# Head products turned by a plain product with a part of the identity, in a decoder layer's two attention stages

**Trace summary.** The page is one execution under the profiler, slowest core; times in us unless marked ns, Lnnn a source line. Parts: engine busy times, 40 slices in busy tenths (PEclk is TensorE's granted clock), DMA queues, the critical chain, the costliest instruction groups (busy, mean ns, idle before and its releaser), DMA issues.

```text
span 1770.6 us, 23472 instructions
## 1 busy us (share of the span) xinstructions
PE 1534.5 (87%) x6690; PEld 667.9 (38%) x6690; DVE 1023.4 (58%) x1993; ACT 881.3 (50%) x1157; POOL 492.9 (28%) x881
## 2 busy tenths in 40 slices
PE   2369999989898989967888999999989688999999
PEld 1112232323233333313333434334333355576766
DVE  4148878777878778766766777777665200112120
ACT  0147767776776777733545565565656100122221
POOL 4412415060606053334353343633610000000000
PEclk9779999999999999978999999999999999999999
DMA  4133130303131222042333333333330356300000
GB/s 151 38 88 86 29 78 29 78 29 77 43 63 59 51 79 60 23 122 75 93 103 101 90 97 96 104 100 102 82 83 16 86 139 156 81 18 18 18 18 24
DMA packets 99827, 127.58 MB, mean 72 GB/s; under 512 B 9334, under 2 KB 85814, under 8 KB 98454
## 3 DMA queue, kind: packets, MB, share of 16 engines
q1 hardware_dynamic: 95260, 117.36, 24.6%
q10 hardware_dynamic: 4480, 9.18, 2.1%
HBM read 91.46 MB, written 35.05 MB: 71 GB/s over the span
## 4 chain that ended last, share of the span: by engine, by line
PE 64%; DVE 14%; issue 8%; ACT 5%; DMA 5%; SPq 3%; POOL 2%; ACTq 0%; DVEq 0%; POOLq 0%
PE psum L605 9%; PE psum L734 6%; PE psum L915 6%; PE psum L906 6%; PE psum L708 5%; PE psum L720 4%; PE psum L698 3%; DVE SS L1433 3%; PE psum L576 3%; DVE mx L1564 3%; PE psum L685 3%; PE psum L595 3%; PE psum L618 3%; PE psum L856 3%; PE psum L588 2%
## 5 line engine op out<-in xcount | busy, mean ns | idle before, releaser
L1433 DVE SCALAR_TENSOR_TENSOR SS<-psum,cs,G 128x512 f32<-128x512 f32 x512 | 358.2, 745 | 159.0 <-ACT G L956 136.3
L1564 DVE TENSOR_REDUCE mx<-psum 128x1 f32<-128x512 f32 x480 | 313.0, 688 | 140.9 <-PE psum L708 137.3
L1036 ACT ACTIVATE PP<-psum 128x1024 f32<-128x1024 f32 x256 | 257.4, 1023 | 176.4 <-PE psum L720 169.3
L962 ACT ACTIVATE PP<-SS 128x1024 f32<-128x1024 f32 x256 | 269.6, 1053 | 33.7 <-DVE SS L1433 31.7
L605 PE MATMUL psum<-PP,v 128*64 128x512 f32 x1024 | 280.1, 626 | 4.9 <-ACT PP L962 4.8
L956 ACT ACTIVATE G<-psum,cs 128x512 f32<-128x512 f32 x256 | 175.8, 687 | 160.9 <-PE psum L595 149.2
L708 PE MATMUL psum<-heads 96*128 96x512 bf16 x480 | 173.0, 390 | 16.9 <-DVE mx L1564 13.0
L720 PE MATMUL psum<-heads 99*128 99x512 bf16 x508 | 155.5, 389 | 16.9 <-issue 16.2
L734 PE MATMUL psum<-PP,vx 128*32 128x512 f32 x1024 | 141.3, 622 | 4.7 <-ACT PP L1036 4.7
L1111 ACT ACTIVATE heads<-psum 128x512 f32<-128x512 f32 x64 | 38.2, 597 | 160.5 <-PE psum L906 160.5
L708 PEld LDWEIGHTS psum<-heads 96*128 96x128 bf16 x480 | 46.9, 98 | 186.7 <-DVE mx L1564 141.4
(11 more groups left out here) (197 smaller groups left out, 1932.0 us busy)
## 6 DMA issues: line engine op xcount, KB each, us to landing
scr_xk<-part SPq DMA_DIRECT2D x96, 128.0 KB
heads<-scr_xk SPq DMA_DIRECT2D x32, 384.0 KB, 4.2
sq<-scr_n SPq DMA_DIRECT2D x32, 256.0 KB
heads<-scr_q SPq DMA_DIRECT2D x32, 256.0 KB, 6.2
heads<-scr_k SPq DMA_DIRECT2D x32, 256.0 KB, 7.0
v<-in_mask SPq DMA_DIRECT2D x8, 1024.0 KB, 5.0
scr_k<-part SPq DMA_DIRECT2D x48, 128.0 KB
scr_xq<-part SPq DMA_DIRECT2D x48, 128.0 KB
```

The lines of the kernel that those rows point to most:

```text
L962: nc.scalar.activation(PP[:, kb // 2, 2 * (kb % 2):2 * (kb % 2) + 2], SS[:, kb % 2], ACT.Exp).then_inc(exp_done, 1)
L1036: nc.scalar.activation(PP[:, kb % 2, 2 * p:2 * p + 2], psum[:, 2 * p:2 * p + 2], ACT.Exp, scale=float(XD) ** -0.5).then_inc(xexp_done, 1)
L1433: vec.scalar_tensor_tensor(SS[:, kb % 2, half], PAIR[kb % 2][half][:], cs[:, half, h:h + 1], G[:, kb % 2], ALU.mult, (ALU.add, ALU.subtrac ...
L1564: vec.tensor_reduce(mx[:, i % NB, 4 * g + i // NB:4 * g + i // NB + 1], MAXB[i % 2], AX.X, ALU.max, negate=True).then_inc(m_done, 1)
```

**Starting point.**

- median of 3 runs: 1771.14 us
- profiled execution, its own time: 1772.42 us
- its span in the trace: 1770.6 us
- mean granted clock of TensorE: 0.956
- PE (matmul) busy: 1534.5 us, 87%, 6690 instructions
- PEld (weight load) busy: 667.9 us, 38%, 6690 instructions
- DVE busy: 1023.4 us, 58%
- ACT busy: 881.3 us, 50%
- POOL busy: 492.9 us, 28%
- share of PE in the chain that ended last: 64% (DVE 14%, issue 8%, ACT 5%, DMA 5%)

**Reference program.**

```python
# self: per head, value width 32
L1, L2 = cos(q1, k1) * scale, cos(q2, k2) * scale
G = tanh(gain * (L1 - L2))
attn = softmax(L1 + G) - lambda_full * softmax(L2 - G)
y = rmsnorm(attn @ v) * subln * 0.5
x = x + y @ Wo.T + bo
# cross: 16 heads of width 16
x = x + concat(softmax(mask(Q @ K.T / 4)) @ V) @ w_o.T
# dense layer, weights composed of the 32 best of 64 primitives
x = x + gelu(x_norm @ W1) @ W2
```

**Change tried.** The block of `acc` stays the stationary operand. Instead of `transpose` with the whole 128 x 128 identity it is a `matmul` whose moving operand is the columns of the identity that are used: 2 x 33 = 66 in the self stage, 4 x 17 = 68 in the cross stage. The results lie closer together in the PSUM bank, and the VectorE instructions that read them have the new strides.

```diff
+NV, NX = VD + 1, XD + 1
...
                 elif kind == "head":
                     for t in range(NB):
-                        last = nc.tensor.transpose(o[:, t * P:(t + 1) * P], acc[:, i % 2, t * P:(t + 1) * P], ident)
+                        last = nc.tensor.matmul(o[:, t * 2 * NV:(t + 1) * 2 * NV], acc[:, i % 2, t * P:(t + 1) * P],
+                                                ident.rearrange("p (a c) -> p a c", a=2)[:, :, 0:NV], start=True, stop=True)
...
                 elif kind == "group":
                     for t in range(NB):
-                        last = nc.tensor.transpose(o[:, t * P:(t + 1) * P], acc[:, i, t * P:(t + 1) * P], ident)
+                        last = nc.tensor.matmul(o[:, t * 4 * NX:(t + 1) * 4 * NX], acc[:, i, t * P:(t + 1) * P],
+                                                ident.rearrange("p (a c) -> p a c", a=4)[:, :, 0:NX], start=True, stop=True)
...
             def finish_head(h, o, read, count, par, values_placed=False):
 
-                T = o.rearrange("p (t c) -> p t c", t=NB)
-                link(vec.reciprocal(rr[:, :, 0:2], T[:, :, VD::64]))
+                T = o[:, 0:NB * 2 * NV].rearrange("p (t c) -> p t c", t=NB)
+                link(vec.reciprocal(rr[:, :, 0:2], T[:, :, VD::NV]))
                 vec.tensor_tensor(t1[:], T[:, :, 0:VD], rr[:, :, 0:1].broadcast_to([P, NB, VD]), ALU.mult)
-                vec.scalar_tensor_tensor(t2[:], T[:, :, 64:64 + VD], nlam[:], rr[:, :, 1:2].broadcast_to([P, NB, VD]),
+                vec.scalar_tensor_tensor(t2[:], T[:, :, NV:NV + VD], nlam[:], rr[:, :, 1:2].broadcast_to([P, NB, VD]),
                                          ALU.mult, ALU.mult).then_inc(read, 1)
...
             def finish_group(g):
 
-                T = XJOB.rearrange("p (t j c) -> p t j c", t=NB, j=4)
+                T = XJOB[:, 0:NB * 4 * NX].rearrange("p (t j c) -> p t j c", t=NB, j=4)
```

**Effect.** New time over old: 1.0145, so slower.

| | before | after |
|---|---|---|
| median | 1771.86 us (4 runs) | 1796.01 us (4 runs, 1792.38 to 1803.55) |
| ratio | | 1.0145 (1.0101 to 1.0188) |
| profiled execution, its own time | 1772.42 us | 1794.92 us |
| its span | 1770.6 us | 1793.1 us |
| PE busy | 1534.5 us, 6690 instructions | 1574.0 us, 7074 instructions |

What follows compares the result with a forecast made beforehand. The prediction took TensorE to set the pace, with weight loads as the price. 0.5 us more for each of 64 heads and 32 groups makes 48 us; four fifths, 38 us, passed on gives 1809 us, range 1783 to 1837 us.

Steps and rivals of the forecast that it cites:

- TensorE sets the pace in both stages: Self and cross stage: TensorE products make the chain; four transpositions take 0.59 us a head, 0.62 us a cross group.
- a load of 128 columns of f32 costs 108 ns: Turning products: loads cost 0.84 ns a column, so 128 columns occupy the load path about 108 ns.
- a transposition costs 148 ns: Self stage before: four transpositions take 0.59 us, 148 ns each; a transposition's recorded load, 141 ns, is 49 ns shorter.
- a group would take 1.09 us: Turning job: middle between 0.86 us (loads back to back) and 1.32 us (load and matmul alternating), 0.5 us more.
- The sum of TensorE time: Both stages: 0.5 us more for each of 64 heads and 32 groups makes 48 us.
- I pass on four fifths: Both stages: TensorE's waits for VectorE or ScalarE, some tenth idle, absorb part of 48 us; 38 us reach the end.
- The way to the other side: Second loads hide behind matmuls: a group takes 8 x 57 ns = 0.46 us, 96 groups bring 12 us: 1759 us.
- VectorE's work unchanged: Readers of the turned block: VectorE reads the same element counts from PSUM at another stride, so its work stays.

**Why the prediction held in its mechanism and overshot in its size.**

The main cause of the loss is the weight loads. A transposition of a 128 x 128 f32 block is one load and one matmul. The plain f32 product that replaced it is recorded as two loads and two matmuls, and each of its loads still has all 128 columns of `acc`, whatever number of identity columns is streamed. The loads follow each other at 111 ns and pace the job. A transposition takes its turn as long, 109 ns, so what doubled is the number of turns: eight against four. In the chain a self job was 0.59 us with four transpositions, 1.04 us with the eight matmuls and 1.93 us with sixteen, that is about 0.15 us once and 0.11 us for each pair. By busy time TensorE spends 1.12 us against 0.67 us on a self head, 1.00 against 0.62 on a cross group, 41.2 us more over 64 heads and 32 groups. The time went from 1771.86 to 1796.01 us, ratio 1.0145 (1.0101 to 1.0188); measured again, 1.0133 (1.0106 to 1.0160).

Two runs isolate this. With the product kept plain but all 128 columns of the identity streamed, which saves nothing, the kernel took 1790.91 us, 1.0115 of before, with loads again 111 ns apart. With as many instructions and as few streamed columns as the change, but loads of 64 columns (half the queries left out), the loads were 58 ns apart and the kernel took 1773.38 us, 1.0009 (0.9993 to 1.0025) of before. The Trainium skill, "TensorE: Matmul & The Clock Gate", section "LDWEIGHTS (loading the stationary operand)", gives the number of columns divided by 1.2 as the ns of a load, which makes 107 for 128 and 53 for 64; the spacings of 111 and 58 ns are 4 to 5 ns above that. The Trainium skill, same page, section "Part 2: What happens when you issue a matmul", says that the next weights can be loaded while a matmul runs; the trace agrees, since 66 or 128 streamed columns hide behind the same loads.

Point by point:

- That TensorE sets the pace in both stages: held in the main. The prediction took it from 30 us of the chain in which nothing but TensorE stands; in the chain over the whole self stage of the kernel before, VectorE's additions hold 8.8%, ScalarE's exp 3.4% and time without a visible wait 9.6%. TensorE's busy time rose by 39.5 us and the span by 22.5 us, and 15.3 us of those lie between the first and the last turning job of the self stage, 5.2 us between those of the cross stage.
- That a load of 128 columns of f32 costs 108 ns, worked out from durations of loads of 32, 64 and 128 columns: held, 111 ns. The difference of durations between sizes gave it; the duration itself, 190 ns, is not what a load occupies.
- That a transposition costs 148 ns, a fourth of the job's 0.59 us, and that its load is 49 ns shorter: misread. Four transpositions are 4 x 109 ns and 0.15 us that a job takes once. The shorter record of the load, 141 against 192 ns, bought nothing: the starts follow at 109 and 112 ns.
- That a group would take 1.09 us, the middle between loads back to back (0.86 us) and load and matmul in turns (1.32 us): near the 1.04 us of a self job in the chain, but by luck. Load and matmul do not take turns: then 128 streamed columns instead of 66 would have cost some 0.4 us more a group, and they cost 0.04 us in the self and 0.07 us in the cross stage. The loads run back to back, 8 x 111 = 0.89 us, and the 0.15 us that come once stand beside them. The 0.59 us of before held these 0.15 us and the 0.86 us did not; going halfway to 1.32 us happened to put them back.
- The sum of TensorE time, predicted 48 us (0.5 us for each of 96 groups), was 41.2 us: 0.45 us for a self head and 0.39 us for a cross group. About half of the difference lies in each stage. Counted as four more loads a group at the predicted 108 ns, it would have come to 41.5 us.
- The step that failed in size is "I pass on four fifths". Of 41.2 us added 24 us reached the end in the first measurement, of 42.8 us 21.2 us in the second: 0.5 to 0.6. In the trace of the first measurement TensorE's waits for VectorE's additions and ScalarE's exp in the self stage fell from 11.6 to 3.0 us, and its idle time by 17.0 us in all (236.1 to 219.1 us). Four fifths was a judgement from a tenth of idle time and not worked out from rows. With the products made twice, a second dose of 87.6 us cost 92.0 us, and TensorE's idle time hardly fell further, from 218.4 to 216.8 us. So waits took a part of the first dose and almost nothing of the second. That a delay of TensorE shortens the waits that follow it until there are none left to shorten fits these numbers; no run shows it by itself. The 92.0 us are also a sum of unequal parts: the self stage grew by 66.0 us for 60.2 us added, the cross stage by 19.2 us for 27.4 us at a higher granted clock (0.98 against 0.96).
- The way to the other side, that the matmuls and not the loads would pace a group (1759 us): out. It needed loads of 57 ns, and only with half the weights were they 58 ns. Even then the kernel took 1773.38 us and nothing was gained, since eight pairs at 58 ns and the 0.15 us that come once make 0.61 us and not 0.46.
- VectorE's work unchanged: held. The readers of the turned block take 197, 291, 341 and 424 ns a piece, against 198, 292, 342 and 424; only the cross stage's reciprocal went from 249 to 258 ns.

So the prediction of 1809 us was 13 us too high. Of the 38 us that were to be added, 24 came: 5.5 us of the difference are the size of the groups (6.8 x 0.8), 8.8 us the share that passes (41.2 us, by 0.59 instead of 0.8). With the change in the self stage alone the kernel took 1784.88 us, in the cross stage alone 1778.27 us, against 1771.88 us.

Three things stay open: whether both parts together cost slightly more than the sum of each alone (21.2 against 19.4 us by medians, 1.33% against 0.85% by ratios); what the 0.15 us are that every self job takes once; and whether the load or the matmul, both of 128 columns, sets the 109 ns of a transposition.

**What to carry to other kernels.**

Count weight loads before streamed columns: where the streamed side of a product is shorter than the stationary side, taking columns off it saved nothing here, and turning an f32 block by a plain product pays two full loads where a transposition pays one. Price a load by how its duration grows with its size, or by its spacing in a run of them, not by the duration of one instruction, and do not divide a job's time by its instructions: compare jobs of four, eight and sixteen, and what comes once falls out. And when a first few tens of us are added to the leading engine, its waits may take a part, about half here; a second dose of twice the size passed in full.

**What the runs showed of the hardware that was not expected.**

- A transposition's load has a shorter record than a product's of the same block, 141 against 192 ns, both 128 columns of f32, and yet is no cheaper: the starts follow each other at 109 and 112 ns.
- A recorded matmul of 66 columns lasts as long as a transposition's of 128, 273 ns; with 64 weight columns instead of 128 it lasts 220 ns. Between these products the duration followed the stationary side.
- With plain products of all 128 columns the mean granted clock was 0.960 to 0.964 in four runs, against 0.950 to 0.958 in 20 runs of the kernel before on the same chip and 0.951 to 0.957 in eight runs of the change. That may be why this kernel, with 5.2 us more in its turning rows than the change, took no longer; no run tested it.
